# One of two slot tables written by GpSimd, and the tables' product two places earlier in TensorE's order

## What was changed

GpSimd, which had nothing to do until the list of tokens is complete, writes the second choice's `in_tile` table in sixteen operations of 128 columns, one per group of tokens, each with a per-partition scalar from `near`. VectorE writes the first choice's table in one operation of 2048 columns as before. The tables' product stands ahead of the last two step sizes ("M" 6 and 7) in TensorE's order, where it stood ahead of the last one. It waits for all sixteen of GpSimd's operations.

```diff
--- before.py
+++ after.py
@@ -363,6 +363,8 @@
         far_set = sem("far_set")
         in_tile_set = sem("in_tile_set")
         of_tile_set = sem("of_tile_set")
+        near_set = sem("near_set")
+        far_in_tile = sem("far_in_tile")
         token_set = sem("token_set")
         norm3 = sem("norm3")
         rms_sum = sem("rms_sum")
@@ -437,7 +439,7 @@
         SECOND_BANK = Steps(A=C, L=1, B=C, U=C, K=1, W=C, M=2 * C, R=1, Z=2 * C)
         SECOND_MM = Order(("A", 0), ("A", 1), ("A", 2), ("B", 0), ("B", 1), ("A", 3), ("B", 2), ("L", 0),
                           ("U", 0), ("U", 1), ("U", 2), ("B", 3), ("U", 3), ("K", 0), *(("W", c) for c in range(C)),
-                          *(("M", i) for i in range(2 * C - 1)), ("R", 0), ("M", 2 * C - 1),
+                          *(("M", i) for i in range(2 * C - 2)), ("R", 0), ("M", 2 * C - 2), ("M", 2 * C - 1),
                           *(("Z", i) for i in range(2 * C)),
                           *(("Y", c) for c in range(C)))
         SECOND_ACT = Steps(A=C, B=C, U=C, W=C, M=2 * C, Z=2 * C)
@@ -740,6 +742,10 @@
                     pool.indirect_dma_start(yt_dram[:, :], bass.IndirectOffsetOnAxis(ap=dest[:, n:n + 1], axis=0),
                                             y_ring[:, n % RING, :], None).then_inc(y_out, 16)
 
+            pool.wait_ge(near_set, 1)
+            for t in range(T):
+                nc.gpsimd.tensor_scalar(in_tile[:, 1, t, :], row("iota"), near[:, 1, t:t + 1], None, ALU.is_equal)\
+                    .then_inc(far_in_tile, 1)
             pool.wait_ge(xn_out, 16 * C)
             pool.wait_ge(token_set, 1)
             for n in range(NT):
@@ -1403,13 +1409,15 @@
             ch.did(v.tensor_scalar(far_i[:, :, :], pos_i[:, :, :], 7, None, ALU.logical_shift_right))
             ch.settle()
             ch.did(v.tensor_copy(far[:, :, :], far_i[:, :, :]))
-            ch.did(v.tensor_copy(near[:, :, :], near_i[:, :, :]))
+            v.tensor_copy(near[:, :, :], near_i[:, :, :]).then_inc(near_set, 1)
             ch.settle()
+            dve.wait_ge(near_set, 1)
             for k in range(2):
                 v.tensor_tensor(of_tile[k][:, :, NT:2 * NT], row("iota")[:, 0:NT].unsqueeze(1).broadcast_to([P, T, NT]),
                                 far[:, k, :].unsqueeze(2).broadcast_to([P, T, NT]), ALU.is_equal).then_inc(far_set, 1)
-                v.tensor_tensor(in_tile[:, k, :, :], row("iota").unsqueeze(1).broadcast_to([P, T, P]),
-                                near[:, k, :].unsqueeze(2).broadcast_to([P, T, P]), ALU.is_equal).then_inc(in_tile_set, 1)
+                if k == 0:
+                    v.tensor_tensor(in_tile[:, k, :, :], row("iota").unsqueeze(1).broadcast_to([P, T, P]),
+                                    near[:, k, :].unsqueeze(2).broadcast_to([P, T, P]), ALU.is_equal).then_inc(in_tile_set, 1)
                 dve.wait_ge(far_set, k + 1)
                 ch.step(v.tensor_tensor(of_tile[k][:, :, 0:NT], of_tile[k][:, :, NT:2 * NT],
                                         row("iota")[:, k * T + 1:(k + 1) * T + 1].unsqueeze(2).broadcast_to([P, T, NT]),
@@ -1937,7 +1945,7 @@
                 fill_second("W", c, from_h(1, c))
             def find_slots(bank):
                 for k in range(2):
-                    pe.wait_ge(in_tile_set, k + 1)
+                    pe.wait_ge(*((in_tile_set, 1), (far_in_tile, T))[k])
                     pe.wait_ge(of_tile_set, k + 1)
                     for t in range(T):
                         last = pe.matmul(bank[:, 0:2 * NT], in_tile[:, k, t, :], of_tile[k][:, t, :],
@@ -1946,7 +1954,7 @@
 
             for j in range(2):
                 for c in range(C):
-                    if j * C + c == 2 * C - 1:
+                    if j * C + c == 2 * C - 2:
                         pe.wait_ge(second_act, SECOND_ACT.n("M", 0))
                         fill_second("R", 0, find_slots)
                     def mms(bank):
```

## What the kernel has to compute

```python
    x = x + s * g                      # end of the first layer
    xn = _layernorm(x, axis=-1)
    # recurrent branch
    h = xn * rsqrt(mean(xn * xn) + EPS) * w_norm
    u, z = split(h @ W_in.T)           # 256 wide each
    u = silu(u)
    lam = sigmoid(u @ W_dt.T + b_dt)   # the step sizes
    # along each sequence: state = lam * state + (1 - lam) * u
    s = xn + (state * silu(z)) @ W_out.T
    # experts
    probs = softmax(xn @ Wr + br)      # 16 experts
    vals, idx = top_k(probs, 2)
    w = vals / vals.sum()
    # for both choices of each token:
    # y = layernorm((silu(xn @ W1[e]) * (xn @ W3[e])) @ W2[e]) * gamma[e] + beta[e]
    x = x + s * silu(sum_k w_k * y_k)
```

## Where the time went without the edit

| what | value |
| --- | --- |
| time, median of 3 | 1143.44 us (1142.39 to 1145.37) |
| the profiled execution | 1146.17 us, span 1144.4 us |
| PE busy | 1068.1 us (93%) |
| DVE busy | 895.1 us (78%) |
| ACT busy | 813.9 us (71%) |
| POOL busy | 337.9 us (30%) |
| `near` and `far` complete on DVE | 950.6 us |
| all tables complete on DVE | 959.46 us |
| tables' product on PE | 960.36 to 961.9 us |
| list of tokens complete on DVE | 963.63 us |
| recurrence on DVE | 963.74 to 977.12 us |
| last silu of the gate products on ACT | 971.20 us |
| first slot tile turned on PE | 972.10 us |

### One profiled run, no edit

One profiled execution on the slowest core, in us unless ns is written; L12 is line 12 of the kernel. 1 busy time (PEld: TensorE's weight loads), 2 busy tenths in 40 slices (PEclk: granted clock), 3 DMA queues, 4 the chain that ended last, 5 costly groups with the idle time before them and its releaser, 6 DMA issues.

```text
span 1144.4 us, 23357 instructions
## 1 busy us (share of the span) xinstructions
PE 1068.1 (93%) x8385; PEld 460.0 (40%) x8385; DVE 895.1 (78%) x1413; ACT 813.9 (71%) x1484; POOL 337.9 (30%) x790
## 2 busy tenths in 40 slices
PE   5979999999999999999999999999999969999990
PEld 2412222222222222222222445444444444899990
DVE  3589999999999999999999755333335879656565
ACT  2669999999999999999999754333335665155553
POOL 1376663223432223322232110000000002456762
PEclk9879999999999999999999999999999979899995
DMA  3312222012111121200101115100000002467854
GB/s 117 139 41 62 63 73 51 26 40 63 35 38 30 31 63 35 47 26 17 49 22 32 58 52 230 37 10 19 18 18 9 19 19 78 132 203 233 238 186 126
DMA packets 61446, 79.73 MB, mean 70 GB/s; under 512 B 28610, under 2 KB 39850, under 8 KB 60818
## 3 DMA queue, kind: packets, MB, share of 16 engines
q1 hardware_dynamic: 48370, 62.56, 18.2%
q0 software_dynamic: 10208, 13.45, 4.7%
q10 hardware_dynamic: 2758, 2.28, 0.7%
HBM read 60.83 MB, written 17.37 MB: 68 GB/s over the span
## 4 chain that ended last, share of the span: by engine, by line
PE 83%; ACT 7%; DVE 3%; issue 2%; DMA 2%; POOL 1%; SPq 0%; ACTq 0%; DVEq 0%; POOLq 0%
PE PS L1669 23%; PE PS L1652 13%; PE PS L1806 10%; PE PS L1796 9%; PE PS L1637 8%; PE PS L1999 8%; PE PS L2009 3%; ACT xn L847 1%; ACT ctx_sb L847 1%; ACT xnT L847 1%; ACT o_sum L854 1%; DVE mx L1112 1%; PE PS L1565 1%; PE PS L1955 1%; PE PS L1571 1%
## 5 line engine op out<-in xcount | busy, mean ns | idle before, releaser
L1112 DVE TENSOR_REDUCE mx<-PS 128x1 f32<-128x1024 f32 x512 | 584.8, 1210 | 4.7 <-PE PS L1637 4.6
L1637 PE MATMUL PS<-big 56*128 56x512 bf16 x1024 | 201.8, 382 | 9.7 <-DVE mx L1112 9.3
L1652 PE MATMUL PS<-big 59*128 59x512 bf16 x1024 | 208.8, 390 | 0.0
L847 ACT ACTIVATE ctx_sb<-PS 128x512 f32<-128x512 f32 x344 | 184.2, 597 | 14.4 <-PE PS L1652 5.6
L847 ACT ACTIVATE xnT<-PS 128x512 f32<-128x512 f32 x340 | 182.1, 597 | 13.4 <-PE PS L1652 4.5
L847 ACT ACTIVATE xn<-PS 128x512 f32<-128x512 f32 x340 | 182.1, 597 | 12.1 <-PE PS L1652 3.1
L1242 DVE TENSOR_TENSOR ctx_sb<-big,PS 128x512 f32<-128x512 f32 x128 | 87.8, 687 | 115.5 <-PE PS L1806 70.4
L899 ACT ACTIVATE big<-PS,col_sb 128x512 f32<-128x512 f32 x128 | 87.7, 686 | 123.2 <-PE PS L1796 114.2
L668 POOL TENSOR_SCALAR m_top<-mx 128x1 f32<-128x1 f32 x256 | 71.8, 285 | 346.7 <-DVE mx L1112 346.5
L733 POOL DMA_INDIRECT late<-xn_dram,gate_p x47 | 54.6, 1162 | 313.8 <-DVE gate_p L1443 273.1
L1652 PEld LDWEIGHTS PS<-big 59*128 59x128 bf16 x1024 | 55.4, 93 | 211.3 <-ACT ctx_sb L847 60.9
(11 more groups left out here) (252 smaller groups left out, 1065.5 us busy)
## 6 DMA issues: line engine op xcount, KB each, us to landing
big<-in_w_in SPq DMA_DIRECT2D x47, 512.0 KB, 4.3
o_dram<-o_sum SPq DMA_DIRECT2D x32, 256.0 KB, 2.0
big<-parts_dram POOLq DMA_DIRECT2D x42, 128.0 KB, 4.6
w_bufs<-in_w SPq DMA_DIRECT2D x16, 256.0 KB, 2.6
big<-in_w_out SPq DMA_DIRECT2D x2, 2048.0 KB, 10.2
w_bufs<-o_dram SPq DMA_DIRECT2D x24, 128.0 KB, 2.7
big<-parts_dram SPq DMA_DIRECT2D x62, 48.0 KB
big<-m_dram SPq DMA_DIRECT2D x128, 3.0 KB
```

Source lines behind the costliest of these rows:

```text
L847: nc.scalar.activation(probs[i % SLOTS][:, r, :], PS[:, SB + n % SLOTS, :], ACT.Exp, scale=DH ** -0.5).then_inc(exp_done, 1)
L1112: v.tensor_reduce(mx[:, b % 2, 2 * u + half:2 * u + half + 1], PS[:, MB + 2 * half:MB + 2 * half + 2, :].rearrange("p b n -> p (b n)"), AX ...
L1637: mm = pe.matmul(PS[:, MB + 2 * half + k, :], q_all[rows_of, h, t * P:(t + 1) * P], k_all[rows_of, h, half * CH:(half + 1) * CH], start=Tr ...
L1652: pe.matmul(PS[:, SB + n % SLOTS, :], k_all[rows_of, h, at:at + P], q_all[rows_of, h, qc * CH:(qc + 1) * CH], start=True, stop=True).then_ ...
```

## Expected

TensorE was taken as the engine always busy where the change acts. A 4.5 us stall waiting for GpSimd's table, partly won back by the slot tiles, left 2 us lost: 1145.3 us, range 1141.8 to 1149.0.

## On the chip

Run time went up by 0.71%.

The changed kernel takes 1152.15 us (1150.73 to 1155.66, five runs) against 1142.66 us (1141.77 to 1145.37, five runs) before: a ratio of 1.0071, with a 95% interval of 1.0051 to 1.0091. That is 8.1 us slower (5.8 to 10.4). The profiled execution took 1151.46 us, its span is 1149.7 us.

A forecast was written before the change was run, and what follows sets the result against it.

The forecast's parts named there:

- GpSimd is held up by VectorE: GpSimd's table: beside VectorE's two-input work until about 958.2, perhaps only one GpSimd operation finishes at each VectorE operation's end.
- Its size: GpSimd's sixteen comparisons: 0.45 to 0.55 us each, some nine left after VectorE's two-input work, table ready near 963.
- The stall shifts everything behind it by as much: TensorE stalls 4.5 us at the tables' product; last two step sizes, recurrence and gate products shift equally.
- The slot tiles win some back: First slot tiles, then at a reduced clock, may recover part of the 4.5 us shift, leaving 2 us lost.
- The prize is small: End of the stretch: places known 1.72 us earlier, but only about 0.9 us to be had, 1142.5 us in all.

The follow-up runs named there:

- the 14 and 16 runs: The kernel before, unchanged, run again beside the follow-up experiments: medians 1144.69 us (14 runs) and 1144.12 us (16 runs).

## Afterwards

### Why the prediction was wrong

The forecast was 1145.3 us with a range to 1149.0. The measured loss was 8.1 us, four times the 2 us expected. The forecast made its 2 us of a stall of 4.5 us less 2.5 us that the slot tiles would win back. The traces have a stall of 5.7 us and 2.5 us of lower clock behind it, 8.2 us together, and nothing won back against a kernel whose slot tiles already run at full clock.

**Main cause.** GpSimd's table was ready 14.6 us after it was begun, because VectorE's own table operations held GpSimd up; alone it takes 9.3 us. TensorE wanted it 9.0 us after the tables were begun (measured with both tables on VectorE). All that stands behind the product in TensorE's order, the last two step sizes, the recurrence on VectorE that needs them, and the gate products, was late by that wait. TensorE idled 5.7 us, then did the next 4.2 us of work in 6.7 us at the lower clock. With the new order and both tables on VectorE the kernel took 1142.73 us, against 1144.69 us before in the same rounds (ratio 0.9994, 0.9977 to 1.0011); with GpSimd's table and the old order 1150.01 us (1.0049); with GpSimd's table and the product behind both step sizes 1147.18 us (1.0031).

**GpSimd is held up by VectorE: right.** It was read from a gather that took 3.98 us beside VectorE's scan and 0.94 alone. With VectorE made to wait, the sixteen comparisons took 9.29 us instead of 14.63, none longer than 628 ns; beside VectorE one took 3.36 us. The Trainium skill, in "GPSIMD Engine Reference", "Key points", says that GpSimd shares its SBUF interfaces with VectorE and contends with two-input instructions; the runs agree, and the rows show five comparisons finished beside six two-input instructions and 0.60 us beside a reduction with one input.

**Its size: too small.** The forecast had one comparison at 0.45 to 0.55 us, scaled up from one of 64 columns (0.32 us), some nine of them left when VectorE's two-input work ends, and the table near 963. They start 0.58 us apart, eleven were left at 958.9, and the table came at 965.3. Alone they would have taken 9.3 us, close to the 9.0 us after which the product's second half ran when VectorE wrote both tables; so nearly all of the wait, 5.3 of 5.7 us by this sum, is VectorE's holding GpSimd up, and not GpSimd's own pace. The stall was 5.7 us where 4.5 us were forecast.

**The stall shifts everything behind it by as much: too small.** The recurrence started 8.5 us later than before (972.27 against 963.74), more than the stall. The missing term is TensorE's clock, which the forecast put at nothing. The granted clock fell to 0.50 within the wait, and the stretch from the product's second half to the gate products took 6.71 us. With the wait filled by other matmuls and the clock at 1.00 it took 4.20 us, as it did with both tables on VectorE. The gate products started 21.4 us after VectorE's first table operation, against 13.2 us with both tables on VectorE and the new order. Of these 8.2 us, 5.7 are the wait and 2.5 the clock.

**The slot tiles win some back: failed against the kernel's usual time.** This step turned a shift of 4.5 us into a loss of 2. It rests on the profiled execution of before, in which the first slot tiles ran at the lower clock (0.50 from 974 to 980). These are two groups of their matmuls in that execution, and the same two with the new order and both tables on VectorE:

```profile
972.84 3.01 PE L1999 MATMUL PS<-big 128*128 128x128 f32 x16 [0.45 <-ACT big L1001]
...
976.79 3.75 PE L1999 MATMUL PS<-big 128*128 128x128 f32 x16 [0.72 <-ACT big L1001]
```

```profile
971.73 2.02 PE L1999 MATMUL PS<-big 128*128 128x128 f32 x16 [0.45 <-ACT big L1001]
...
974.68 2.02 PE L1999 MATMUL PS<-big 128*128 128x128 f32 x16 [0.82 <-ACT big L1001]
```

Trace against trace the gain is there: the recurrence starts 8.5 us later in the changed kernel and the span is only 5.3 us longer, so 3.2 us are won back. But the profiled execution of before took 1146.17 us, 3.5 us above the median of the five runs and 1.5 to 2.1 us above those of the 14 and 16 runs; of all these 35 runs, seven took 1146 us or more. The execution with the order alone, 1142.46 us, has both groups at full clock, and nothing is to be won from there. How often the kernel before runs its slot tiles at the lower clock is not shown. Had every run of it lost these 3.2 us, the order alone should have gained about as much, and its interval allows 2.6 us at most.

What stands behind the last step size then keeps its length. In the changed kernel and in the five other profiled kernels with the product ahead of the last step size, the slots' third group of matmuls starts 14.2 us after the recurrence does (972.27 to 986.43 in the changed kernel, 963.43 to 977.60 with the order alone), and the span ends 163.0 to 163.3 us after that. So in these traces the time goes with the start of the recurrence, one for one. The gate products start 0.2 us before it in each of them, so that these traces do not tell which of the two sets the end.

**The prize is small: right as far as it shows.** The gain to be had was put at 0.9 us. With the order alone the kernel is 0.7 us faster by the ratio, with an interval from 2.6 us faster to 1.3 us slower, so it can't be told from nothing.

Not settled: what the time would be with a table of GpSimd's that is ready after 9.3 us while VectorE writes its own tables on time. No run had both.

### What to carry to other kernels

Work moved to GpSimd beside VectorE costs more than its time alone, as long as VectorE runs instructions with two tensor inputs: here 5 of 16 comparisons were finished in 8.2 us, just behind VectorE's last two-input operation, and 9.3 us became 14.6. Before giving a piece of a critical table to it, see when the consumer wants it, and what stands behind that consumer in its engine's order: here the step sizes behind the product fed a 13.4 us recurrence. A stall of TensorE can cost more than its length: here 5.7 us of idle were followed by 2.5 us of lower clock. And before crediting a gain to a stage seen slow in one profile, compare that execution's own time with the median.

### What was not expected of the hardware

Two idle times of TensorE of nearly the same length, 2.06 and 2.12 us, were followed by different clocks: 0.50 from 966 to 968 with the wait filled by six matmul calls, and 1.00 with the product behind both step sizes. The amount of idle time alone did not tell whether the clock would fall.

VectorE was hardly slowed by GpSimd in return: its 2048-column table took 2.37 us beside it and 2.29 us without.
